# A gated cross-attention and expert kernel: keys loaded on another queue, biases summed in another format, and each round's products in another order

**Profiler page.** The page is one execution under the profiler, slowest core; times in us unless marked ns, Lnnn a source line. Parts: engine busy times, 40 slices in busy tenths (PEclk is TensorE's granted clock), DMA queues, the critical chain, the costliest instruction groups (busy, mean ns, idle before and its releaser), DMA issues.

```text
span 516.0 us, 7751 instructions
## 1 busy us (share of the span) xinstructions
PE 507.5 (98%) x2795; PEld 444.9 (86%) x2795; DVE 336.2 (65%) x748; ACT 269.8 (52%) x498; POOL 261.3 (51%) x211
## 2 busy tenths in 40 slices
PE   8999999999999999998999999999999999999997
PEld 7888888878888888886799998999999899998986
DVE  2789638349799658978855765464754637555583
ACT  4665768546665356535663844535455265543420
POOL 2223448247486000059746665929568394883800
PEclk9999999999999999999999999999999999999999
DMA  4788780022275978897899531735629156321103
GB/s 169 254 275 300 278 305 1 0 83 82 83 244 205 342 277 320 282 305 262 313 360 322 178 111 57 255 127 188 212 76 309 54 198 202 111 95 41 42 22 143
DMA packets 52246, 96.47 MB, mean 187 GB/s; under 512 B 5200, under 2 KB 24928, under 8 KB 52080
## 3 DMA queue, kind: packets, MB, share of 16 engines
q1 hardware_dynamic: 50448, 90.40, 50.9%
q10 hardware_dynamic: 1760, 5.58, 3.2%
HBM read 76.82 MB, written 19.14 MB: 186 GB/s over the span
## 4 chain that ended last, share of the span: by engine, by line
PE 82%; DMA 6%; DVE 5%; ACT 3%; issue 2%; SPq 1%; DVEq 0%; ACTq 0%
PE ps L1601 19%; PE ps L1522 18%; PE ps L1490 17%; PE ps L1620 13%; PE ps L1558 4%; PE ps L1582 4%; PE ps L1591 2%; PE ps L1739 2%; DMA g_scratch<-a 2%; DMA art_raw<-r_scratch 2%; DMA xbuf<-in_x 1%; PE ps L1609 1%; DVE ring L1018 1%; DMA kt<-in_keys_t 1%; PE ps L1464 1%
## 5 line engine op out<-in xcount | busy, mean ns | idle before, releaser
L1522 PE MATMUL ps<-ring,lhs 128*128 128x512 f32 x672 | 153.9, 390 | 0.0
L1522 PEld LDWEIGHTS ps<-ring,lhs 128*128 128x128 f32 x672 | 125.9, 188 | 26.7 <-issue 0.7
L1601 PE MATMUL ps<-art,xnt 128*128 128x288 f32 x768 | 107.0, 297 | 0.5 <-DVE xnt L1018 0.4
L1601 PEld LDWEIGHTS ps<-art,xnt 128*128 128x128 f32 x768 | 103.3, 189 | 1.6 <-DVE xnt L1018 0.6
L1490 PE MATMUL ps<-wq,wk 128*128 128x512 f32 x384 | 88.8, 394 | 0.0
L1490 PEld LDWEIGHTS ps<-wq,wk 128*128 128x128 f32 x384 | 73.1, 191 | 15.4
L1620 PE MATMUL ps<-bt,zs 128*128 128x512 f32 x294 | 69.5, 390 | 0.0
L1620 PEld LDWEIGHTS ps<-bt,zs 128*128 128x128 f32 x294 | 54.6, 188 | 11.0
L560 POOL TENSOR_TENSOR lhs<-lraw,lhs 128x512 fp32r<-128x512 f32 x24 | 38.8, 1648 | 30.8 <-DVE lraw L1018 16.9
L560 POOL TENSOR_TENSOR wk<-wk_raw,wk 128x512 fp32r<-128x512 f32 x16 | 25.7, 1606 | 50.8 <-ACT wk L686 50.8
L1018 DVE TENSOR_TENSOR ring<-bq,ring 128x512 fp32r<-128x512 f32 x40 | 40.9, 1051 | 16.1 <-ACT ring L686 16.0
(11 more groups left out here) (154 smaller groups left out, 764.0 us busy)
## 6 DMA issues: line engine op xcount, KB each, us to landing
bq<-in_ctx_t SPq DMA_DIRECT2D x8, 1024.0 KB, 9.4
g_scratch<-a SPq DMA_DIRECT2D x8, 1024.0 KB, 7.7
xt<-in_x_t SPq DMA_DIRECT2D x8, 1024.0 KB, 6.9
gb<-g_scratch SPq DMA_DIRECT2D x8, 1024.0 KB, 9.1
xs<-in_x SPq DMA_DIRECT2D x16, 512.0 KB, 4.5
cn_raw<-in_ctx SPq DMA_DIRECT2D x16, 512.0 KB, 6.0
out_x<-xs SPq DMA_DIRECT2D x31, 256.0 KB, 2.1
xbuf<-in_x ACTq DMA_DIRECT2D x10, 512.0 KB, 4.0
```

Source lines behind the costliest of these rows:

```text
L1522: last = nc.tensor.matmul(ps[:, s % 2 * 4 + b, :], lhs[m][:, a, k, b * P:(b + 1) * P], ring[:, k, c, :], start=(k == 0 and q == 0), stop=( ...
L1601: last = nc.tensor.matmul(ps[:, 2 * i + h, 0:ZC], xnt[i][:, a, k, :], art[:, c, k, h, :], start=(n < 2), stop=(n >= 46))
```

**Old kernel.**

| What | us |
| --- | --- |
| median of 3 runs | 517.66 |
| profiled execution, its own time | 517.79 |
| its span | 516.0 |
| PE busy | 507.5 (98%) |
| DVE / ACT / POOL busy | 336.2 / 269.8 / 261.3 |
| PE before its first matmul | 0.99 |
| PE waiting for the keys, at 4.78 | 0.84 |
| end of PE's last matmul to the end | 2.9 |
| granted TensorE clock, mean | 1.000 |

**Reference program.**

```python
x = x + tanh(g_xattn) * attention(layernorm(x), ctx)     # Q = ln(x) Wq^T + bq, K = ctx Wk^T + bk,
                                                         # softmax(Q K^T / sqrt(1024)) applied to ctx itself
def ffn(x):                                              # x: 16 x 128 rows of 1024
    q = einsum('bsd,rd->bsr', x, Wq_w)                   # router, 16 wide
    scores = einsum('bsr,er->bse', q, keys)              # 64 experts
    top_vals, top_idx = top_k(scores, 16)
    gate = scatter(softmax(top_vals), top_idx)
    z = einsum('bsd,nd->bsn', x, A_w)                    # 64 experts x rank 8 = 512
    z_gated = z * gate, for each expert's 8 columns
    return einsum('bsn,on->bso', z_gated, B_w) * 2
x = x + tanh(g_ffn) * ffn(layernorm(x))
```

**Change tried.** The keys go out on ACT's queue behind the router weights, and eight warm-up matmuls become ten. The copy of the router's result waits later on DVE. The bias rows, two float32 products, become four float32r ones, placed after the third chunk of slot 0. Scores of pair 0 move to bank 3, their probabilities are transposed one chunk later, and the last tile's normalized rows have a buffer of their own. A round from p = 1 on runs z of tile 0, P1, P7, attention, P6, P5, P2, z of tile 1, P4, P3, where it ran z of tile 0, attention, P1, z of tile 1, P7, P2, P6, P5, P4, P3. ACT and DVE are put in an order to match. GpSimd's program is the same. The diff, cut:

```diff
-            return 7 * p + 1 + m
+            order = range(7) if p == NPAIR - 2 else (P1, P7, P6, P5, P2, P4, P3)
+            return 7 * p + 1 + order.index(m)
...
         def score_bank(p):
-            return 0 if p == 0 else 4
+            return 3 if p == 0 else 4
...
                     load_wk(k)
-                else:
-                    sp.dma_start(kt[:], keys_t).then_inc(rk_in, 16)
...
             act.dma_start(rw[:], router_w).then_inc(rk_in, 16)
+            act.dma_start(kt[:], keys_t).then_inc(rk_in, 16)
             act.dma_start(wk_raw[:, 0, :], wk_d[0:P, 0:H2]).then_inc(wk_in[0], 16)
...
+            act.wait_ge(uv_ready, 1)
+            copy(ones_r[:], ones[:], v_hi)
+            copy(v_split[:, 0, :], v_bc[:], v_hi)
...
+                elif p < NPAIR - 1:
+                    act.wait_ge(xnt_done, 4 * p + 2)
                 else:
-                    act.wait_ge(xnt_done, 4 * p + 2)
-                nc.scalar.activation(xn[:], x_of(p, i), ACT.Identity, bias=x_shift[:, i:i + 1],
+                    act.wait_ge(sc_done, NPAIR)
+                nc.scalar.activation(xn_of(p, i)[:], x_of(p, i), ACT.Identity, bias=x_shift[:, i:i + 1],
...
@@ -962,33 +978,39 @@
                     act.wait_ge(zc_raw, 2 * q + 2)
                     copy(zs[:, ZS1:ZS4 + 1, 0].rearrange("p m k t -> p m (k t)"),
                          zs_raw[:, ZS1:ZS4 + 1, 1].rearrange("p m k t -> p m (k t)"), zc_hi)
-                if p + 1 < NPAIR:
-                    square(p + 1, 0)
-                    square(p + 1, 1)
+                if p == 0:
+                    square(1, 0)
+                    square(1, 1)
                 if p == NPAIR - 1:
                     exp_top(p, 0)
                     exp_top(p, 1)
+                if 1 <= p < NPAIR - 1:
+                    exp_top(p, 0)
                 if p >= 1:
                     act.wait_ge(o_done, o_count(q, P1))
                     if q >= 1:
                         act.wait_ge(ou2_set, q)
                         act.wait_ge(v11_set, q)
                     copy(o_p1[:], ps[:, o_banks(P1, q), :], op1_set)
-                if p < NPAIR - 1:
+                if p == 0:
                     exp_top(p, 0)
-                if p + 1 < NPAIR:
                     normalize(p + 1, 0)
-                if p == 0:
                     split_bt(P3)
                 if p >= 1:
                     act.wait_ge(o_done, o_count(q, P7))
                     if q >= 1:
                         act.wait_ge(o22_set, q)
                     copy(o_e[:], ps[:, o_banks(P7, q), :], oe_set)
+                if 1 <= p < NPAIR - 1:
+                    square(p + 1, 0)
+                    square(p + 1, 1)
+                    normalize(p + 1, 0)
+                if p + 1 == NPAIR - 1:
+                    normalize(p + 1, 1)
+                if 1 <= p < NPAIR - 2:
+                    split_cn(p + 2, 0)
                 if p < NPAIR - 1:
                     exp_top(p, 1)
-                if 1 <= p < NPAIR - 2:
-                    split_cn(p + 2, 0)
                 if 1 <= p < NPAIR - 1:
                     act.wait_ge(o_done, o_count(q, P5))
                     if q >= 1:
...
                     split_xnt(p + 1, 0)
+                if p + 1 < NPAIR - 1:
                     normalize(p + 1, 1)
...
-                if k == 0:
-                    dve.wait_ge(r_done, 1)
-                    nc.vector.tensor_copy(r_rows[:].rearrange("p k h e -> p (k h e)"), ps[:, 7, :]).then_inc(r_set, 1)
                 dve.wait_ge(const_in, 16)
...
                 if k == 0:
+                    dve.wait_ge(r_done, 1)
+                    nc.vector.tensor_copy(r_rows[:].rearrange("p k h e -> p (k h e)"), ps[:, 7, :]).then_inc(r_set, 1)
...
                 if s == 0:
+                    dve.wait_ge(v_hi, 2)
+                    tt(v_split[:, 1, :], v_bc[:], f(v_split[:, 0, :]), ALU.subtract).then_inc(v_lo, 1)
                     dve.wait_ge(mt_raw, 16)
...
@@ -1404,17 +1428,19 @@
                 if p >= 1:
                     split_xnt(p, 1)
                 split_pt(p + 1)
+                top_scores(p, 0)
+                if p >= 1:
+                    gate_z(p, 0)
                 add_attended(p + 1, 0)
                 add_attended(p + 1, 1)
-                top_scores(p, 0)
                 norm2(p + 1)
-                gate_z(p, 0)
+                if p == 0:
+                    gate_z(p, 0)
+                else:
+                    take_ou2(p - 1)
+                    take_o11(p - 1)
                 top_scores(p, 1)
                 gate_z(p, 1)
-                if p >= 1:
-                    take_o11(p - 1)
-                if p >= 1:
-                    take_ou2(p - 1)
                 if p >= 1:
                     take_o21(p - 1)
                 split_xnt(p + 1, 0)
...
-            for _ in range(8):
+            for _ in range(10):
                 nc.tensor.matmul(ps[:, 6, 0:P], ones[:], ones[:], start=True, stop=True)
...
                     order = [(b, q) for b in range(8) for q in range(3)]
-                    if n < 2:
+                    if n == 0:
+
+                        order.sort(key=lambda bq_: (bq_[0] == 7, bq_[1]))
+                    if n == 1:
                         order.sort(key=lambda bq_: bq_[1])
...
                     pr, m = divmod(s - 2, 7)
-                    if s == 12 and b == 0:
-                        pe.wait_ge(pt_lo, 1)
                     if s == 12 and b == 1:
                         pe.wait_ge(ct_set, 1)
+                    if s == 12 and b == 3:
+                        pe.wait_ge(pt_lo, 1)
                     pe.wait_ge((p1_set, e_set, c11_set, u2_set, u4_set, c21_set, c12_set)[m], Q4 * pr + b + 1)
...
+            def bias_rows():
+
+                pe.wait_ge(v_lo, 1)
                 for h in range(2):
-                    last = nc.tensor.matmul(ps[:, 5 + h, :], ones[:], v_bc[:, h * H2:(h + 1) * H2],
-                                            start=True, stop=True)
+                    for c in range(2):
+                        last = nc.tensor.matmul(ps[:, 5 + h, :], ones_r[:], v_split[:, c, h * H2:(h + 1) * H2],
+                                                start=(c == 0), stop=(c == 1))
                 last.then_inc(uv_done, 1)
...
                     half, q, kk, h = n // 24, n // 8 % 3, n // 2 % 4, n % 2
+                    if n == 0:
+                        pe.wait_ge(xnt_lo, 4 * p + 2 * i + 2)
...
+                if k == 2:
+                    bias_rows()
...
-                    if s == 11 and k == 2:
+                    if s == 11 and k == 3:
                         transpose_probs(0)
...
-                pe.wait_ge(xnt_lo, 4 * p + 4)
                 if p >= 1:
                     pe.wait_ge(zr_set, 2 * q + 2)
+                    if p >= 2:
+                        pe.wait_ge(o12_set, q)
+                    pe.wait_ge(xnt_lo, 4 * p + 4)
+                    out_product(q, P1)
+                    out_product(q, P7)
                 attend(p + 1, 0)
                 if p == 0:
                     pe.wait_ge(c12_set, Q4 * NPR)
+                else:
+                    pe.wait_ge(oe_set, q + 1)
                 attend(p + 1, 1)
                 if p >= 1:
-                    if p >= 2:
-                        pe.wait_ge(o12_set, q)
-                    out_product(q, P1)
+                    pe.wait_ge(zg_set, 2 * p + 1)
+                    out_product(q, P6)
+                    out_product(q, P5)
+                    pe.wait_ge(x1_set, 2 * (p + 1) + 2)
+                    out_product(q, P2)
                 pe.wait_ge(x1_set, 2 * (p + 1) + 1)
                 experts_in(p, 1)
                 if p >= 1:
-                    pe.wait_ge(x1_set, 2 * (p + 1) + 2)
-                    out_product(q, P7)
-                    out_product(q, P2)
-                    pe.wait_ge(zg_set, 2 * p + 1)
-                    out_product(q, P6)
-                    out_product(q, P5)
                     pe.wait_ge(o11_set, q + 1)
                     out_product(q, P4)
                     pe.wait_ge(op1_set, q + 1)
```

More of the change, by code:

```diff
@@ L91, in gated_xattn_moe @@
         v_bc = at("v_bc", 192, [P, D])
+        v_split = at("v_split", 48, [P, 2, D], f32r)
+        ones_r = at("ones_r", 56, [P, P], f32r)
         A_AT = {P1: 64, P7: 96, P2: 80, P6: 16, P5: 0, P4: 32, P3: 48}
@@ L134, in gated_xattn_moe @@
         xn = at("xn", 108, [P, D])
+        xn_last = at("xn_last", 128, [P, D])
         rw = at("rw", 108, [RD, D])
@@ L200, in gated_xattn_moe @@
         uv_ready, uv_done, uv_set = sem("uv_ready"), sem("uv_done"), sem("uv_set")
+        v_hi, v_lo = sem("v_hi"), sem("v_lo")
         btc_in, btc_set, btc_st = sem("btc_in"), sem("btc_set"), sem("btc_st")
@@ L279, in x_of, with xn_of @@
             return t if h is None else xs[p % 3][:, i, h * H2:(h + 1) * H2]
+        def xn_of(p, i):
+            return xn_last if (p, i) == (NPAIR - 1, 1) else xn
         def o_count(p, m):
-            return 7 * p + 1 + m
```

(19 more changed lines are left out.)

**Predicted.** PE was taken to bound the kernel, busy for 507.5 of 516.0 us. Gains of 2.2 + 1.0 + 0.9 + 0.7 less a loss of 2.3 made 2.5 us off 517.7: 515.2 us, range 511.5 to 519.0 us.

**After the run.** Change in run time: +1.2%.

The changed kernel takes 523.89 us against 517.69 us, median of four runs each; the ratio is 1.0125, with a 95% interval of 1.0103 to 1.0147. It is slower by about 6 us. The profiled execution took 523.76 us, with a span of 522.0 us against 516.0 us.

The account below looks back on a forecast made before the run.

Parts of the forecast that it names:

- 2.2 at the probabilities: Ahead of the rounds: twelve matmuls (2.7 us) moved before the transpose cover PE's wait for the probabilities, gaining 2.2 us.
- 0.9 at the bias rows: Bias rows ahead of the rounds: from 1.82 us to four matmuls of 0.227 us, 0.91 us in all, saving 0.9 us.
- 0.7 at the start: First 14 large matmuls: unbroken warm-up may bring full speed sooner, up to 1.7 us back, 0.7 us counted.
- 1.0 for the last tile's buffer: Last tile's normalized rows: their own buffer removes PE's wait of 1.0 us.
- The loss at P1: P1 behind z of tile 0 waits for GpSimd's low part: 0.3 us in five rounds, 0.8 in round 1, 2.3 us.
- the rival of the forecast: GpSimd no earlier: P1 stalls 1.45 us in six rounds, 8.7 against gains of 4.8, 521.6 us; slower by over 0.3%: 0.15.

**Why the prediction was wrong.**

The forecast was 515.2 us, faster by 2.5 us; the change made the kernel slower by about 6 us, from 517.69 to 523.89 us. The main cause is the new order of the rounds. Put alone into the kernel before, it made 521.80 us, ratio 1.0079 (1.0051 to 1.0107); with the order alone put back, the changed kernel took 519.06 us, ratio 1.0019 (0.9991 to 1.0047). By the traces rounds 1 to 6 took 187.3 us before, 191.5 us with the change, and 186.1 us with the change in the old order: the order costs 5.4 us. Of these, 3.1 us went when GpSimd made the low parts for P1 and P7 first, 1.6 us more when GpSimd also held off while DVE worked on the gate in round 6, and 0.7 us in round 1 stayed. With both, the new order took 519.16 us, which the runs do not tell from the 519.06 us of the old one.

Two steps of the forecast failed. The loss by the order was put at 2.3 us and measured 5.4 us: round 1 was counted too small, and the gate was not counted at all. And gains of 3.8 us ahead of the rounds (2.2 at the probabilities, 0.9 at the bias rows, 0.7 at the start) came out as a loss of 1.6 us: there a wait of PE, or its busy time, was taken for the cost of a stretch that in fact hung on DVE, and the 0.7 us are not shown at all. The second step makes more of the whole miss: 5.4 us lie ahead of the rounds and 2.9 us in them, where a net loss of 1.3 us was forecast (2.3 less 1.0 for the last tile's buffer) and 4.2 us were measured.

The loss at P1: right in its mechanism, and in rounds 2 to 6 nearly in its size. The forecast was that P1, now right behind z of tile 0, waits for the low part from GpSimd, by 0.3 us in five rounds and 0.8 us in round 1, 2.3 us in all. In rounds 2 to 6 GpSimd did come sooner, as forecast: its sums began 2.5 us after z began, in place of 4.0 us. Rounds 2 to 5 grew by 0.44 us each. In round 4 P1 began 2.54 us after the last part of z began, and 2.21 us where it had no wait, so it stood 0.33 us, and P1 and P7 took 0.10 us longer; the profile's wait of 0.16 us counts only from the modelled end of z, ahead of which the next product can start. In round 1 GpSimd came no sooner, since it split context until 297.6 us: P1 stood 1.45 us, which is what the rival of the forecast gave for every round, and round 1 grew by 1.6 us. When GpSimd made the parts for P1 and P7 first and ACT's order was fitted to it, with the matmuls left in the new order, rounds 2 to 5 fell back to 31.46 us and the rounds gave back 3.1 of the 5.4 us. The rival that GpSimd comes no earlier, with 521.6 us, thus occurred in round 1 alone; its time was passed on other ways.

A loss that the forecast had not at all: DVE's gate operations, moved beside GpSimd's operations, became slower, and in round 6 that put a wait of 0.94 us on PE. There the gate took 0.97 and 1.23 us for two operations that took 0.16 and 0.26 us once GpSimd was held off, and round 6 fell by 1.6 us; with that and GpSimd's order, round 6 took 27.96 us in place of 30.00 us. This also ate the 1.0 us that the last tile's own buffer was forecast to save. That term was right by itself: in the old order the buffer made round 6 1.1 us shorter than before.

The 2.2 us at the probabilities: the step that failed was to take a wait of PE for a cost of PE. The chain of waits of the kernel before ran through DVE, the store of `g_scratch` (10.9 us), a load of rows, DVE again, the load of `art_raw` (7.8 us) and the softmax, and only then through PE. Behind the softmax DVE still had some 16 us of work to do, up to the sums in `a` that the attention waits for, and stood idle for only 0.5 us of it in the kernel before and in the changed one (236.60 to 252.69 us, and 238.06 to 254.31 us). So PE, a chunk ahead, found the next stop there: the changed kernel waits 0.3 us for the split probabilities and 2.4 us for `a` ahead of attention, 2.7 us where it waited 2.2 us. In the changed kernel these 0.5 us are one wait for ACT, which has stood 3.8 us for context rows:

```profile
248.30 1.06 ACT L693 ACTIVATE cn<-cn_raw 128x1024 fp32r<-128x1024 f32 x1 [3.81 <-DMA cn_raw<-in_ctx]
...
254.35 3.04 PE L1616 MATMUL ps<-cn,pt 128*128 128x512 f32 x12 [2.38 <-DVE a L1200]
```

That load landed after 5.3 to 5.9 us in the five kernels with the new edits ahead of the rounds and after 3.2 us in the two without; why is open. From the end of the first matmul stage to that attention it took 155.98 us in place of 154.86 us, and 155.28 us with the old bias rows: even then the covered wait gained nothing.

The 0.9 us of the bias rows: the matmuls fell to 0.90 us as forecast, but the stretch did not gain. ACT stood for 6.3 us until 109.67 us for the late rows and handed a chunk to DVE at 110.60 us, where it did so at 107.25 us before. DVE had stood idle for 3.7 us between 108 and 116.1 us, which the delay used up. GpSimd's low parts of `lhs`, which wait for DVE, began 3.3 us later, and so three of DVE's low parts of `ring` ran beside them, where before only the first did. They took 1.77 us each; before it was 1.77 us for the first and 1.28 us for the other two together. Before and in the changed kernel:

```profile
123.95 2.98 DVE L1018 TENSOR_TENSOR ring<-bq,ring 128x512 fp32r<-128x512 f32 x3
...
124.80 5.17 DVE L1041 TENSOR_TENSOR ring<-bq,ring 128x512 fp32r<-128x512 f32 x3
```

PE waited 0.67 us for them at 126 us. With the old bias rows back they took 2.97 us, that wait was gone and the stretch was 0.7 us shorter, not longer. That the chain of DVE carries the whole delay of 1.1 us to the attention was argued; two thirds of it were measured.

The keys and the warm-up: 0.7 us were counted as a gain, and no gain is shown. The keys came in time, and the router's sixteen matmuls took 1.99 us in place of 3.67 us, but in two other executions with the same edits at the start they took 3.67 us again. The first rows of `wk`, one place later on ACT's queue, landed at about 7.0 us, where ACT used them at 5.8 us before, and PE waited 1.5 us. The granted clock then was 0.50, the lower of its two levels (1.2 GHz), between 9.3 and 13 us, and the first matmul stage ended at 98.37 us in place of 97.87 us. Other executions with the same edits at the start ended this stage between 97.28 and 98.65 us, and one with the old start at 98.34 us, so the 0.5 us are not shown to come from the change, and no run took the keys alone. For the clock the Trainium skill, "TensorE: Matmul & The Clock Gate", Part 1, says that a gate sets the rate by how busy the array has lately been; the fall behind a wait of 1.5 us agrees with that.

**What to carry to other kernels.**

When one engine is busy without a gap through a loop, a new order of its work has no gain in that loop, only new deadlines for the others: for each moved instruction, compare its new start with the end of the last input it reads, not with the old wait list. A wait shown on the busiest engine is only worth its length if the chain that feeds it ends there; where the chain runs on through another engine, the wait reappears at the next handover. And before moving small VectorE work on the path to a new place, look at what GpSimd does at that time.

**What the runs showed of the hardware.**

Some small DVE operations wait out a GpSimd operation that runs beside them. These are four groups of them, before the change and with it (count, busy us, mean ns, idle before):

```profile
L1260 DVE SCALAR_TENSOR_TENSOR gate_sum<-gate_sum,tanh_g 128x1 f32<-128x1 f32 x16 | 4.7, 291 | 0.5
L1257 DVE SCALAR_TENSOR_TENSOR gate<-sc 128x64 f32<-128x64 f32 x16 | 4.2, 260 | 5.3 <-ACT sc L843 5.2
L1262 DVE TENSOR_SCALAR gate<-gate,gate_sum 128x64 f32<-128x64 f32 x16 | 5.1, 317 | 0.6
L1214 DVE TENSOR_SCALAR att_scale<-att_scale,tanh_g 128x2 f32<-128x2 f32 x8 | 2.5, 319 | 0.3
...
L1282 DVE SCALAR_TENSOR_TENSOR gate_sum<-gate_sum,tanh_g 128x1 f32<-128x1 f32 x16 | 13.1, 816 | 0.5
L1279 DVE SCALAR_TENSOR_TENSOR gate<-sc 128x64 f32<-128x64 f32 x16 | 12.8, 800 | 0.5
L1284 DVE TENSOR_SCALAR gate<-gate,gate_sum 128x64 f32<-128x64 f32 x16 | 12.5, 778 | 0.6
L1236 DVE TENSOR_SCALAR att_scale<-att_scale,tanh_g 128x2 f32<-128x2 f32 x8 | 7.5, 938 | 0.3
```

With the old order put back into the changed kernel they took 290, 261, 317 and 316 ns. They make 29.4 of the 35.5 us by which DVE's busy time grew. The copies and maxima of `sc` kept their 0.2 us. The Trainium skill, "SBUF — State Buffer", Who interferes with whom, says that a DVE instruction with two SBUF inputs contends with a GpSimd instruction that reads SBUF, and that `tensor_scalar` can, where its operands allow its two-port mode, the later one being blocked until the first ends. The rows of round 6 agree: 0.97 us beside a GpSimd addition, 0.16 us without, and the ends of the two engines lie within 0.06 us.

The record of the granted clock and the matmuls' own times need not agree at the start. Before the change the record says 1.00 from 9.3 to 13 us, and ten matmuls of 512 columns fill those 3.7 us; in the changed kernel it says 0.50, and ten fill them too:

```profile
9.30:13.00 3.70, 3.70 (x10) 2.94 (x11) 3.66 (x5) 0.06 (x1) 1.27 (x1) 1.00 0.00 0
...
9.30:13.00 3.70, 3.70 (x10) 2.82 (x10) 3.66 (x6) 1.51 (x6) 1.28 (x1) 0.50 0.00 0
16.00:30.00 14.00, 14.00 (x64) 11.58 (x63) 10.40 (x14) 9.15 (x19) 4.23 (x3) 1.00 0.87 296
```

The first stretch is of the kernel before, the other two are of the changed kernel (from and to, us, then busy us and count of PE, weight loads, DVE, ACT and POOL, the granted clock, and the DMA's share and GB/s): 0.37 us a matmul in the first two, 0.22 us in the last. By the durations the lower clock was there before the change too; that is inferred from them, against the record.
